# One table set for logarithm and exponential, and a twelve-matmul product in two halves, in a four-layer graph network

### What is the reference?

```python
x = _layernorm(x + _L0_gnn_ref(x, adj, ...))   # 3 steps of message passing with adj, two small linear maps
x = _layernorm(x + _L1_gnn_ref(x, adj, ...))   # graph attention: 8 heads, then an output layer
x = _layernorm(x + _L2_gnn_ref(x, adj, W))     # convolution with the normalised adjacency
x = _layernorm(x + _L3_gnn_ref(x, adj, ...))   # graph attention with additive scores

def _layernorm(x, axis=-1, eps=1e-05):
    m = jnp.mean(x, axis=axis, keepdims=True)
    v = jnp.var(x, axis=axis, keepdims=True)
    return (x - m) / jnp.sqrt(v + eps)

def gat_layer(x, graph, W, b):                 # L1, for each head
    h = x @ W
    s = jnp.einsum('bnd,bmd->bnm', h, h) * graph
    s = jnp.where(s == 0.0, NEG_INF, s)
    a = jax.nn.softmax(s, axis=2)
    return jnp.einsum('bnm,bmd->bnd', a, h) + b

# L2, the convolution
A_td = A + jnp.eye(n)
dinv = jax.lax.rsqrt(jnp.sum(A_td, axis=1))
A_hat = dinv[:, None] * A_td * dinv[None, :]
H = jnp.einsum('bmd,nm->bnd', X, A_hat)
X_p = jnp.einsum('bnd,kd->bnk', H, W)
```

### What does the change do?

A load of the set that holds both functions is placed ahead of the loop. The twelve products are issued as six at t=0 and six at t=1 of the same slot; the copy that reads bank 6 on ScalarE moves from t=0 to t=1 too.

```diff
             act.wait_ge(s_slope, 1)
+            act.preload_act_table_set("natural_log_exp_and_others")
+            act.wait_ge(s_slope, 1)
             for g in range(STEPS_ALL):
...
-                if g in PROP:
-                    q = PROP[g]
+                if g - 1 in PROP:
+                    q = PROP[g - 1]
                     act.wait_ge(p_pe, q + 1)
                     if q >= 1:
                         act.wait_ge(p_x, q)
                     act.copy(eT[:, :], banks[6][:, :]).then_inc(p_eT, 1)
...
+            def split_half(bank, half):
+
+                for m in (2 * half, 2 * half + 1):
+                    pe.matmul(bank[:, :], v_hi[0][:, m, :], AT_hi[:, m, :], start=(m == 0), stop=False)
+                    pe.matmul(bank[:, :], v_hi[0][:, m, :], AT_lo[:, m, :], start=False, stop=False)
+                    mm = pe.matmul(bank[:, :], v_lo[0][:, m, :], AT_hi[:, m, :], start=False, stop=(m == T - 1))
+                return mm
...
                     pe.wait_ge(*reader6)
-                    split_product(banks[6], 0).then_inc(p_pe, 1)
+                    split_half(banks[6], 0)
+                if g - 1 in PROP:
+                    q = PROP[g - 1]
+                    split_half(banks[6], 1).then_inc(p_pe, 1)
                     reader6 = (p_eT, q + 1)
```

### Where does the old version spend its time?

One profiled execution on the slowest core, in us unless ns is written; L12 is line 12 of the kernel. 1 busy time (PEld: TensorE's weight loads), 2 busy tenths in 40 slices (PEclk: granted clock), 3 DMA queues, 4 the chain that ended last, 5 costly groups with the idle time before them and its releaser, 6 DMA issues.

```text
span 1540.2 us, 25584 instructions
## 1 busy us (share of the span) xinstructions
PE 1376.3 (89%) x7535; PEld 740.2 (48%) x7535; DVE 1168.0 (76%) x2611; ACT 1101.9 (72%) x2503; POOL 422.5 (27%) x1066
## 2 busy tenths in 40 slices
PE   6998689999999999999999999898989998998645
PEld 5665445445545454445444445454545454544322
DVE  3325589888889887888798888889788888886434
ACT  3213178888888887888788887888788878886543
POOL 1020033333333332333233323332333223331100
PEclk9999889999999999999999999999999999999767
DMA  8000000000000010001000100010001000010000
GB/s 155 9 1 0 0 8 22 22 15 22 15 15 16 15 36 8 15 15 35 15 15 15 33 18 8 22 29 22 8 15 35 15 15 15 17 33 8 21 9 19
DMA packets 44345, 31.29 MB, mean 20 GB/s; under 512 B 31904, under 2 KB 33440, under 8 KB 44208
## 3 DMA queue, kind: packets, MB, share of 16 engines
q1 hardware_dynamic: 42224, 28.99, 7.1%
q10 hardware_dynamic: 1984, 0.66, 0.2%
HBM read 27.24 MB, written 2.39 MB: 19 GB/s over the span
## 4 chain that ended last, share of the span: by engine, by line
PE 35%; issue 26%; POOL 10%; DVE 7%; ACT 7%; POOLq 0%; DVEq 0%; ACTq 0%
PE bank L1027 10%; PE bank L779 10%; POOL pb L537 4%; POOL pn L538 3%; PE bank L898 3%; POOL ng L542 2%; ACT pr L719 2%; DVE ex L1310 2%; ACT L645 2%; PE bank L1044 2%; DVE sc L1268 2%; PE bank L911 2%; PE bank L902 2%; PE bank L900 2%; ACT pT_all L685 1%
## 5 line engine op out<-in xcount | busy, mean ns | idle before, releaser
L719 ACT ACTIVATE pr<-ex,ng 128x512 f32<-128x512 f32 x576 | 412.1, 720 | 177.8 <-POOL ng L542 142.7
L1268 DVE CUSTOM_DVE_ANT_0 sc<-bank,A 128x512 f32<-128x512 f32 x576 | 373.5, 685 | 135.4 <-PE bank L902 113.3
L779 PE MATMUL bank<-ident,pr 128*128 128x128 f32 x2560 | 354.2, 282 | 43.7 <-ACT pT_all L685 43.7
L1310 DVE SCALAR_TENSOR_TENSOR ex<-sc 128x512 f32<-128x512 f32 x576 | 371.2, 685 | 0.0
L779 PEld LDWEIGHTS bank<-ident,pr 128*128 128x128 f32 x2560 | 282.0, 143 | 174.4 <-issue 143.3
L685 ACT COPY pT_all<-bank 128x512 f32<-128x512 f32 x640 | 339.4, 582 | 35.3 <-PE bank L779 34.8
L537 POOL TENSOR_SCALAR pb<-mx 128x2 f32<-128x2 f32 x288 | 133.7, 464 | 718.6 <-DVE mx L1268 695.8
L1027 PE MATMUL bank<-pT_all,xd 128*64 128x512 f32 x1024 | 263.4, 614 | 0.0
L898 PEld LDWEIGHTS bank<-x_st_all,hr 64*128 64x128 f32 x512 | 48.0, 184 | 219.5 <-issue 154.5
L898 PE MATMUL bank<-x_st_all,hr 64*128 64x512 f32 x512 | 128.6, 499 | 22.1 <-DVE mx L1268 21.9
L538 POOL TENSOR_SCALAR pn<-mx 128x2 f32<-128x2 f32 x288 | 138.9, 482 | 0.0
(11 more groups left out here) (176 smaller groups left out, 1699.6 us busy)
## 6 DMA issues: line engine op xcount, KB each, us to landing
hb<-rc_rows SPq DMA_DIRECT2D x128, 128.0 KB, 2.9
ed_bc<-ed_rows SPq DMA_DIRECT2D x16, 256.0 KB, 3.3
G<-in_x_dram SPq DMA_DIRECT2D x4, 512.0 KB, 9.2
X<-in_x_dram SPq DMA_DIRECT2D x4, 512.0 KB, 6.8
out_dram<-X SPq DMA_DIRECT2D x32, 64.0 KB, 2.1
A<-in_adj_dram SPq DMA_DIRECT2D x4, 256.0 KB, 4.7
rc_rows<-rrow SPq DMA_DIRECT2D x64, 4.0 KB
v_st_all<-in_L_gnn_Wh_dram ACTq DMA_DIRECT2D x4, 128.0 KB, 5.9
```

Source lines behind the costliest of these rows:

```text
L719: act.activation(pr[:, 2 * f + h, :], (sc if kind(j) == "L" else ex)[:, 2 * f + h, :], ACT.Exp, bias=ng2[:, f, h:h + 1], scale=GROW if kin ...
L779: return pe.transpose(to, of, ident[0:parts, 0:parts])
L1268: dve.tensor_tensor_reduce(sc[:, 2 * f + h, :], banks[h][:, :], A[:, t, :], 1.0, LOWEST, ALU.mult, ALU.max, mx2[:, f, h:h + 1]).then_inc(h ...
L1310: dve.scalar_tensor_tensor(out=ex[:, 2 * f + h, :], in0=sc[:, 2 * f + h, :], scalar=0.0, in1=sc[:, 2 * f + h, :], op0=ALU.is_equal, op1=AL ...
```

### How fast was the old version?

| | before |
|---|---|
| time, median of 3 runs | 1542.02 us |
| lowest, highest | 1541.01, 1542.54 us |
| profiled execution | 1542.01 us |
| its span | 1540.2 us |
| TensorE busy | 1376.3 us (89%) |
| VectorE busy | 1168.0 us (76%) |
| ScalarE busy | 1101.9 us (72%) |
| GpSimd busy | 422.5 us (27%) |
| 440 to 1480 us: TensorE, VectorE, ScalarE busy | 955.98, 851.86, 825.53 us of 1040 |
| 440 to 1480 us: granted TensorE clock | 0.98 of full speed |
| twelve products (L813 to L815), one matmul | 394 ns |

### What was expected?

The prediction took an almost full TensorE to bound the kernel, so that only its gaps cost time. It summed 34 (loop) + 7 (drain) + 2 (split) = 43 us, 1542 - 43 = 1499 us, range 1486 to 1516.

### Did it help?

The edit saved 3.2% of the run time.

The changed kernel takes 1491.47 us (median of 4 runs, 1488.09 to 1492.94) against 1541.51 us before (4 runs): 50.0 us less, ratio 0.968 with a 95% interval of 0.965 to 0.9709.

A forecast was written before the change was run, and what follows sets the result against it.

The forecast's parts named there:

- The loop: Steady loop: TensorE's 21 waits for the copy, 39.8 us, are the loads' price; some become other waits, 34 us gained.
- The drain: Last three layernorm steps, after 1480 us: each load is uncovered in the chain, 7.7 us, counted as 7.
- The split: Twelve products halved in the loop: transposes of t=1 come 2.4 us earlier, ScalarE starves less, 2 us gained.
- The way to a slower time: Combined set slows each of 640 pairs of exponentials, over 50 ns per instruction: about 1550 us; chance of slower 0.03.

### Why was the prediction right, and where its terms were off?

In this part a root is the logarithm and the exponential of one layernorm step, "the copy" is ScalarE's copy of the transposed probabilities, which TensorE must have before its next transposes, the drain is the end of the loop from 1388 us of the kernel before on, where the pipeline runs empty, and the load-only kernel is the one with the new load ahead of the loop and nothing else changed.

**The outcome's main cause.** All of the gain comes from the 48 table loads of 1283 ns that no longer stand at the 24 roots on ScalarE: in the loop they stood ahead of the copy that TensorE waits for, and in the drain on the longest chain itself. The load-only kernel took 1489.3 us and the kernel with the split alone 1541.3 us; before and the whole change are 1541.5 and 1491.5 us.

**The direction and the size.** The prediction took 43 us off and named 1499 us, within 1486 to 1516. Measured were 50.0 us and 1491.5 us: inside the range, with the gain 7 us larger than its sum.

**The loop: right in mechanism, too small.** The step was that TensorE is the full engine, that only its waits count, that its 39.8 us of waits for the copy are the loads' price, and that part of it would turn into other waits, which leaves 34 us. Putting 36 loads back at the first 18 roots, where they had stood, cost 40.0 us over the load-only kernel (38.4 over the whole change), and in the two profiles the lead at one and the same late instruction is 38.8 us. The count was wrong: the 21 waits of the window were matched to 21 roots, but 18 roots lie in the steady part, with 18 waits and 32.9 us, and the rest of the 39.8 us belonged to the drain. More came back than those 18 waits held. The two profiles show from what. Busy time of the engines in the steady part, before and after (stretch, then its length, PE, PEld, DVE, ACT and POOL busy, granted clock, DMA):

```profile
440.00:1388.00 948.00, 886.23 (x5140) 460.64 (x5140) 800.80 (x1828) 773.71 (x1792) 301.10 (x769) 0.99 0.07 19
```

```profile
440.00:1350.00 910.00, 877.57 (x5138) 457.39 (x5135) 798.89 (x1827) 728.77 (x1753) 305.98 (x765) 1.00 0.07 20
```

TensorE's idle time fell by 29.3 us (61.8 to 32.4), a little less than the 32.9 us of waits, so there was a discount, of 3.6 us. By the prediction's own reasoning the loop would have been worth these 29 us, and it is luck that the 6.9 us of waits counted in from the drain brought the 34 us nearer to the truth. But the same matmuls also took 8.7 us less busy time (886.23 to 877.57), which the prediction left out. Part of this is the clock. Before, there are three short stretches in which the granted clock fell to 1.2 GHz, about half:

```profile
648.00:651.00 3.00, 3.00 (x11) 1.46 (x11) 2.57 (x5) 3.00 (x8) 0.66 (x1) 0.50 0.00 0
825.00:828.00 3.00, 2.34 (x11) 2.37 (x12) 1.38 (x3) 3.00 (x8) 1.85 (x7) 0.52 0.00 0
1290.00:1293.00 3.00, 3.00 (x13) 1.92 (x13) 2.61 (x5) 3.00 (x9) 0.81 (x2) 0.55 0.00 0
```

TensorE's busy time between one early and one late instruction, the same two in every profile (440.33 and 1388.32 us before), goes with the number of such stretches and with the loads:

| kernel | loads at the loop's roots | stretches at 1.2 GHz | TensorE busy |
|---|---|---|---|
| before | 36 | 3 | 886.6 us |
| 36 loads put back there | 36 | 3 | 886.8 us |
| split alone | 36 | 1 | 884.1 us |
| 36 loads moved behind the copy | none | 1 | 880.1 us |
| loads put back in the drain alone | none | 1 | 878.9 us |
| whole change, second profile | none | 1 | 878.9 us |
| whole change | none | 0 | 877.3 us |
| load-only kernel | none | 0 | 877.4 us |

One stretch costs 1.2 to 1.6 us by these rows, so three are an estimated 4 to 5 of the 9 us. The other 4 to 5 us go with the loads at the same number of stretches (884.1 against 878.9). About 1 us of them is one group of eight transposes that falls inside the two instructions only where the loads are (5142 matmuls against 5134); the cause of the rest stays open. With loads at the roots, all seven stretches came just after TensorE had waited 1.75 to 2.36 us for the copy behind a root; the three in the profiles without such loads came after waits of 1.26 and 0.33 us for VectorE. That the loads' gaps bring the clock down is likely from this, and not proven.

**The drain: too few roots.** The step was that the last three roots stand uncovered on the chain, 7.7 us, counted as 7. Six do. With two loads put back at each of the last six roots the kernel took 14.2 us longer, of 15.4 us that they last. The prediction began its drain at 1480 us, while the chain of the kernel before holds a load of each root from 1416.29 us on, and TensorE is busy for only 96.44 of the 153 us from 1388 us on. This is the largest missed term of the sum, 7 us.

**The split: a gain that was none.** The step was that issuing the twelve products as two halves, in two steps one behind the other, lets the transposes of the second step come 2.4 us sooner and starves ScalarE less, 2 us in all. They come 1.4 us sooner, and so do VectorE's next scores, because the twelve products overlap and last 3.1 us and not 12 times 394 ns, 4.7 us. The second half is then paid in the next step, and the lead is back at its old value one step on. The ratio of the split alone to the kernel before is 1.0001 (0.9986 to 1.0016). The copy behind the product waited 7.6 us in all before and 1.1 us with the split alone, which brought no time: ScalarE's idle time there was worth nothing.

**The way to a slower time.** The fear was that the combined set makes the exponentials slower. It does not: 720 ns before, 718 ns after. Its sum did not come out either: there are 640 exponentials in all, in 320 pairs, so 50 ns more for each is 32 us of ScalarE's time, less than the 43 us that it was to eat. The Trainium skill, "ScalarE activation tables: per-element evaluation and per-set limits", section "What a function is on this engine", says that an instruction costs the same whichever table is read, and that two functions in different sets are one load of 1283 ns apart. The load and the exponentials agree in these traces; the logarithm took 289 ns from the combined set and 301 ns from its own.

**Place against amount.** Whether ScalarE's total work or its order costs the time was not asked in the prediction, though its sum rests on the order. 36 loads cost 40.0 us as pairs ahead of the copy, and 9.7 us as single loads two and three steps behind the root, after the copy and ahead of the wait for GpSimd's bias, where ScalarE was idle for about 1 us in many steps. ScalarE is busy for about 45 us more in either case, so the total is not what costs. How much of the difference is the place and how much the spreading over two steps is not shown, as no run has single loads ahead of the copy. An estimate: a pair of 2.57 us caused a wait of 1.83 us on average (32.9 us in 18), so 0.74 us of it were covered; a single load of 1.28 us would then cause 0.54 us, 36 of them 20 us.

**What the parts add up to.** From the load-only kernel upwards, 40.0 us in the loop and 14.2 in the drain, 54.2. From the kernel before downwards, the loop's loads alone removed give 36.5 us (1539.99 to 1503.47) and the drain's alone 11.5 (1540.84 to 1529.30), 48.0. The gain of both, 50.7 us, lies between.

### What carries over to other kernels?

Look for the price of a piece of work on an engine that is not full in the wait that it causes on the engine that is, and take that wait as a first figure: here 32.9 us of waits went with 38.8 to 40.0 us of time. Check that the waits are as many as the pieces, in the steady part and in the drain apart, because in the drain nothing covered a piece: each load of 1.28 us cost 1.18 us there. If such a piece can't be removed, cut it up and move it behind what the full engine needs and ahead of a wait that its own engine has anyway; here that took 40 us down to 10. Cutting the burst on the full engine into two parts moved VectorE's idle time from one step to the next and gained nothing.

### What did the runs show of the hardware?

- A table load takes 1283 ns also when it loads the set that is already there, and nothing else is seen around it: in the timeline before, the load starts 20 ns after the logarithm's end (900.85 to 900.87 us) and the exponential 20 ns after the load's end. The Trainium skill, "ScalarE: Activation LUTs", section "What ACT_TABLE_LOAD costs", adds a drain of about 1380 ns to each switch, 2.66 us in all. No such time shows in this kernel, where a switch took 1.3 us, and the measurement decides.
- Logarithm and exponential run from one set no slower than from two (289 and 209 ns after, 301 and 208 ns before, for 128x8).
- The time of one program moves with the clock in its drain and its loop. The profiled run of the kernel with the products split and nothing else took 1532.84 us where its median is 1541.29, and had one short fall of the granted clock in the loop where the kernel before had three, and 0.81 from 1388 us on against 0.77. The convolution's last twelve products took 5.5 us in the profile before (1474.61 to 1480.13 us), at a granted clock of 0.50, and 3.1 us in the one after (1429.48 to 1432.56), at 1.00, so some two microseconds of a single pair of profiles can be the clock alone. The medians decide here, not the pair.
